# Ten more weight pieces of a decoder layer multiplied in split form, in another order

**Profiler page.** How to read it: one execution, slowest core, us unless ns; L and a number is a source line. 1 busy time by engine, 2 the same in 40 slices (tenths; PEclk the granted TensorE clock), 3 DMA queues, 4 the chain that set the end, 5 groups by cost and what they waited for, 6 DMA issues and landing times.

```text
span 151.5 us, 2492 instructions; the slowest of 8 cores (149.0 to 151.5 us)
## 1 busy us (share of the span) xinstructions
PE 145.2 (96%) x980; PEld 129.5 (85%) x980; DVE 79.8 (53%) x119; ACT 72.5 (48%) x154; POOL 17.7 (12%) x23
## 2 busy tenths in 40 slices
PE   5999999999999999999999999999998999999992
PEld 5579997989899869987998899889987997788861
DVE  0123028884336591864573386256048899813572
ACT  3130435626167855815671774184316999530110
POOL 2013000195030030003000200300400000000100
PEclk9999999999999999999999999999999999999999
DMA  4999999999999999999999999999999700000001
GB/s 105 165 279 375 316 319 342 364 328 318 329 346 361 334 341 359 333 325 337 329 332 351 344 324 320 352 326 341 321 324 350 277 17 2 0 0 0 4 0 69
DMA packets 7645, 39.26 MB, mean 259 GB/s; under 512 B 1233, under 2 KB 1489, under 8 KB 3538
## 3 DMA queue, kind: packets, MB, share of 16 engines
q1 hardware_dynamic: 7634, 39.10, 77.5%
HBM read 38.84 MB, written 0.26 MB: 258 GB/s over the span
## 4 chain that ended last, share of the span: by engine, by line
PE 75%; DMA 13%; ACT 4%; DVE 3%; issue 2%; SPq 1%; DVEq 0%; ACTq 0%
PE bank L430 31%; DMA ffn_w<-in_w_lora_b 8%; PE bank L464 8%; PE bank L456 8%; PE bank L458 7%; DMA raw<-in_weights 5%; PE bank L518 4%; PE bank L504 4%; PE bank L353 3%; PE bank L539 2%; ACT high L612 2%; PE bank L363 1%; PE bank L384 1%; ACT probs L631 1%; DVE ot_lo L768 1%
## 5 line engine op out<-in xcount | busy, mean ns | idle before, releaser
L744 DVE TENSOR_TENSOR low<-raw,high 128x1024 fp32r<-128x1024 f32 x32 | 39.4, 1256 | 17.9 <-ACT high L612 17.8
L612 ACT CAST high<-raw 128x1024 fp32r<-128x1024 f32 x32 | 32.4, 1046 | 11.0 <-DMA raw<-in_weights 7.1
L430 PE MATMUL bank<-ctx_raw,raw 128*128 128x128 f32 x256 | 32.6, 285 | 0.3 <-DMA raw<-in_weights 0.3
L430 PEld LDWEIGHTS bank<-ctx_raw,raw 128*128 128x128 f32 x256 | 31.6, 200 | 0.9 <-issue 0.5
L430 PE MATMUL bank<-cross_t,raw 128*128 128x128 f32 x256 | 30.1, 275 | 0.0
L430 PEld LDWEIGHTS bank<-cross_t,raw 128*128 128x128 f32 x256 | 29.5, 192 | 0.2
L335 POOL TENSOR_TENSOR bias<-bias,mask_add 128x512 f32<-128x512 f32 x8 | 11.2, 1406 | 64.3 <-DMA bias<-in_pos_bias 64.3
L631 ACT ACTIVATE probs<-probs,neg_max 128x128 f32<-128x128 f32 x32 | 12.5, 393 | 3.5 <-DVE neg_max L755 3.5
L456 PE MATMUL bank<-high,ctx_hi 128*128 128x512 f32 x32 | 14.1, 441 | 0.0
L458 PE MATMUL bank<-high,ctx_lo 128*128 128x512 f32 x32 | 12.6, 395 | 0.0
L456 PE MATMUL bank<-high,ot_hi 128*128 128x512 f32 x28 | 11.5, 412 | 0.2 <-DVE ot_lo L768 0.2
(11 more groups left out here) (125 smaller groups left out, 168.1 us busy)
## 6 DMA issues: line engine op xcount, KB each, us to landing
raw<-in_weights SPq DMA_DIRECT2D x31, 1024.0 KB, 17.4
bias<-in_pos_bias SPq DMA_DIRECT2D x8, 256.0 KB, 15.6
raw<-in_weights SPq DMA_DIRECT2D x2, 512.0 KB, 7.9
ffn_w<-in_w_base SPq DMA_DIRECT2D x1, 1024.0 KB, 18.3
qkv_w<-in_w_qkv SPq DMA_DIRECT2D x1, 768.0 KB, 7.7
ffn_w<-in_w_routed SPq DMA_DIRECT2D x1, 272.0 KB, 9.2
ctx_raw<-in_ctx_t SPq DMA_DIRECT2D x1, 256.0 KB, 2.8
x_rows<-in_x SPq DMA_DIRECT2D x1, 256.0 KB, 7.5
```

Source lines behind the costliest of these rows:

```text
L430: ins = pe.matmul(to[:, cols(head)], raw[s][:, C * c + P * head:C * c + P * (head + 1)], of[:, cols(c)], start=c == 0 and head == 0, stop= ...
L612: act.copy(high_part[n % HIGH_RING][:, at], raw[i % RAW_RING][:, at]).then_inc(hi_ready, 1)
L744: dve.tensor_tensor(low_part[s][:, at], raw[s][:, at], high_part[n % HIGH_RING][:, at].bitcast(F32), ALU.subtract).then_inc(lo_ready, 1)
```

**Timings so far.**

| | before |
|---|---|
| time, median of 3 runs | 152.49 us (152.43 to 152.54) |
| the profiled execution | 153.41 us, span of its slowest core 151.5 us |
| PE / PEld busy | 145.2 us (96%) / 129.5 us (85%) |
| DVE / ACT / POOL busy | 79.8 us (53%) / 72.5 us (48%) / 17.7 us (12%) |
| weights and other data moved | 39.26 MB, 259 GB/s over the span |
| largest share of the chain that ended last | PE 75%, DMA 13% |

**Task.**

```python
h   = x + attn_own(layernorm(x))                  # one head of 128, with biases bqkv and bo
q   = rmsnorm(layernorm(h)) * ln_weight @ w_q.T   # -> 32 heads x 128
k,v = ctx @ w_k.T, ctx @ w_v.T
s   = softmax(q @ k.T + position_bias, masked)
a   = layernorm(h) + (s @ v) @ w_out.T
y   = h + a
out = y + ffn(layernorm(y))                       # base product, top-2 of 8 experts, LoRA of rank 16
```

**Change tried.** K3 to K7, Q1 to Q3, Q5 and Q6 go from the native to the split form. A split K or Q piece comes out with the tokens on the partitions, so ScalarE copies it to one of two `taken` buffers, TensorE transposes it in four blocks into the `SPARE` bank (`turn`), and VectorE copies it to `kt` or `qt`. The pieces, and each engine's list, get another order. The eight fetches of the position bias are placed by `BIAS_AFTER`. K0 is fetched as one transfer. The given rows are no longer spread over the partitions by matmuls with ones: the biases and `ln_weight` are fetched as columns, the bias of V is added with the copy of the weighted sum, the output bias by a matmul into the same bank, and `ln_weight` is multiplied in the copy of the turned rows.

```diff
 PIECES = [
...
+    ("K", 0), ("K", 1), ("V", 0), ("K", 2), ("V", 1), ("Q", 0), ("Q", 1), ("Q", 2), ("Q", 3), ("K", 3), ("K", 4),
+    ("Q", 4), ("V", 2), ("K", 5), ("K", 6), ("K", 7), ("O", 0), ("O", 1), ("O", 2), ("Q", 5), ("V", 3), ("V", 4),
+    ("Q", 6), ("O", 3), ("V", 5), ("V", 6), ("Q", 7), ("O", 4), ("O", 5), ("V", 7), ("O", 6), ("O", 7),
 ]
-NATIVE = frozenset([("K", 0), ..., ("K", 7), ("Q", 0), ..., ("Q", 7)])
+NATIVE = frozenset([("K", 0), ("K", 1), ("K", 2), ("Q", 0), ("Q", 4), ("Q", 7)])
+TURNS = [piece for piece in SPLIT if piece[0] in "QK"]
+TURN = {piece: t for t, piece in enumerate(TURNS)}
-FFN_FROM = 25
+FFN_FROM = 24
+BIAS_AFTER = [5, 11, 9, 13, 14, 23, 23, 26]
 TENSOR_ORDER = [
-    ("warm_up", 6, False), ("given",), ("project", "K", 0, 0), ("warm_up", 5, True), ("own_rows",),
-    ("project", "K", 0, 1), ("own_qkv",), ...
+    ("warm_up", 12, False), ("project", "K", 0, 0), ("project", "K", 0, 1), ("own_rows",), ("warm_up", 0, True),
+    ("own_qkv",), ...
+    ("project", "Q", 1, 2), ("scores", 0), ("project", "Q", 2, 0), ("turn", "Q", 1), ("project", "Q", 2, 1), ...
 sync engine
-            sp.dma_start(given_row[:, :], given_rows[:, 2 * P:]).then_inc(given_loaded, 16)
             sp.dma_start(ctx_raw[:, :], ctx_t).then_inc(ctx_loaded, 16)
-            sp.dma_start(raw[0][:, 0:HALF_PIECE], weights[0][:, 0:HALF_PIECE]).then_inc(first_half_loaded, 16)
+            fetch(0)
             sp.dma_start(x_rows[:, :], x).then_inc(x_loaded, 16)
-            sp.dma_start(raw[0][:, HALF_PIECE:PIECE], weights[0][:, HALF_PIECE:PIECE]).then_inc(raw_loaded[0], 16)
-            for part in range(2): ... b_qk
+            for c in range(3): ... b_cols
...
+            for c in range(KC): ... ln_cols
+                for g in range(GROUPS):
+                    if BIAS_AFTER[g] == i:
+                        fetch_bias(g)
 tensor engine
-            def given_spread(): ...
+                pe.matmul(OUT[:, :], ones[0:1, :], b_o_row[:, :], start=True, stop=False)
+                pe.matmul(OUT[:, :], own_ot[:, :], wo[:, :], start=False, stop=True).then_inc(own_out_done, 1)
-                return PRODUCT_BANK[PRODUCT[kind, g] % PRODUCT_RING], ctx_s
+                return PRODUCT_BANK[PRODUCT[kind, g] % PRODUCT_RING], cross_s if kind == "Q" else ctx_s
+            def turn(kind, g):
+                t = TURN[kind, g]
+                pe.wait_ge(product_taken, PRODUCT[kind, g] + 1)
+                after(pe, turn_copied, t)
+                if t == 0:
+                    pe.wait_ge(cross_t_ready, 1)
+                turn_blocks(SPARE, taken[t % 2]).then_inc(turned, 1)
 scalar engine
+                for c in range(KC):
+                    ins = act.activation(cross_t[:, cols(c)], SPARE[:, cols(c)], ACT.Identity,
+                                         scale=ln_cols[:, c:c + 1])
+                    act.copy(cross_s[0][:, :], cross_t[:, :]).then_inc(cross_hi_ready, 1)
+                else:
+                    after(act, turned, TURN[kind, g] - 1)
+                    to = taken[TURN[kind, g] % 2]
 vector engine
+            def cross_rows():
+                dve.wait_ge(cross_hi_ready, 1)
+                dve.tensor_tensor(cross_s[1][:, :], cross_t[:, :], cross_s[0][:, :].bitcast(F32),
+                                  ALU.subtract).then_inc(cross_lo_ready, 1)
+            def turn(kind, g):
+                dve.wait_ge(turned, TURN[kind, g] + 1)
...
+                dve.tensor_copy(to[:, :], SPARE[:, :]).then_inc(turn_copied, 1)
 gpsimd
-            def biased(): ...
```

More of the change, by code:

```diff
@@ new lines @@
+    ("project", "Q", 1, 2), ("scores", 0), ("project", "Q", 2, 0), ("turn", "Q", 1), ("project", "Q", 2, 1),
+    ("project", "Q", 2, 2), ("scores", 1), ("project", "Q", 3, 0), ("turn", "Q", 2), ("turn_probs", 0),
+    ("project", "Q", 3, 1), ("project", "Q", 3, 2), ("weigh", 0), ("project", "K", 3, 0), ("turn", "Q", 3),
+    ("project", "K", 3, 1), ("project", "K", 3, 2), ("project", "K", 4, 0), ("turn", "K", 3), ("project", "K", 4, 1),
+    ("scores", 2), ("project", "K", 4, 2), ("project", "Q", 4, 0), ("turn", "K", 4), ("scores", 3), ("turn_probs", 1),
@@ new lines @@
+    ("project", "Q", 4, 1), ("weigh", 1), ("project", "V", 2, 0), ("scores", 4), ("turn_probs", 2),
+    ("project", "V", 2, 1), ("project", "V", 2, 2), ("project", "K", 5, 0), ("project", "K", 5, 1), ("turn_probs", 3),
+    ("weigh", 2), ("project", "K", 5, 2), ("project", "K", 6, 0), ("project", "K", 6, 1), ("turn", "K", 5),
+    ("turn_probs", 4), ("project", "K", 6, 2), ("project", "K", 7, 0), ("project", "K", 7, 1), ("turn", "K", 6),
[4 rows of a table added]
+    ("project", "V", 4, 0), ("scores", 5), ("weigh", 3), ("project", "V", 4, 1), ("project", "V", 4, 2),
@@ new lines @@
+    ("project", "Q", 6, 0), ("project", "Q", 6, 1), ("weigh", 4), ("project", "Q", 6, 2), ("project", "O", 3, 0),
+    ("turn_probs", 5), ("project", "O", 3, 1), ("turn", "Q", 6), ("project", "O", 3, 2), ("project", "V", 5, 0),
+    ("scores", 6), ("project", "V", 5, 1), ("project", "V", 5, 2), ("project", "V", 6, 0), ("weigh", 5),
+    ("project", "V", 6, 1), ("project", "V", 6, 2), ("project", "Q", 7, 0), ("project", "Q", 7, 1), ("turn_probs", 6),
+    ("project", "O", 4, 0), ("project", "O", 4, 1), ("scores", 7), ("weigh", 6), ("project", "O", 4, 2),
@@ L81 @@
+    ("project", "O", 5, 0), ("project", "O", 5, 1), ("project", "O", 5, 2), ("project", "V", 7, 0),
+    ("project", "V", 7, 1), ("project", "V", 7, 2), ("turn_probs", 7), ("project", "O", 6, 0), ("ffn_ones",),
+    ("weigh", 7), ("project", "O", 6, 1), ("project", "O", 6, 2), ("last",), ("ffn",),
 ]
 SCALAR_ORDER = [
-    ("ctx",), ("given",), ("own_rows",), ("take", "K", 0), ("own_qkv",), ("own_scores",), ("own_turn",),
-    ("high", 0, 0), ("high", 0, 1), ("own_weigh",), ("take", "K", 1), ("take", "V", 0), ("high", 1, 0),
@@ L85 @@
[L85 to L94, removed]
@@ L95 @@
-    ("high", 15, 0), ("take", "Q", 7), ("exp", 6), ("weigh", 5), ("high", 15, 1), ("ffn_ones",), ("exp", 7),
-    ("turn_probs", 6), ("weigh", 6), ("turn_probs", 7), ("weigh", 7), ("ffn",),
+    ("ctx",), ("take", "K", 0), ("own_rows",), ("own_qkv",), ("own_scores",), ("high", 0, 0), ("own_turn",),
+    ("high", 0, 1), ("take", "K", 1), ("own_weigh",), ("take", "V", 0), ("high", 1, 0), ("high", 1, 1),
+    ("take", "K", 2), ("cross_rows",), ("take", "V", 1), ("high", 2, 0), ("high", 2, 1), ("high", 3, 0),
@@ new lines @@
+    ("take", "Q", 0), ("high", 3, 1), ("take", "Q", 1), ("high", 4, 0), ("high", 4, 1), ("exp", 0), ("take", "Q", 2),
+    ("high", 5, 0), ("high", 5, 1), ("turn_probs", 0), ("high", 6, 0), ("high", 6, 1), ("take", "Q", 3), ("weigh", 0),
+    ("take", "K", 3), ("high", 7, 0), ("exp", 1), ("take", "K", 4), ("exp", 2), ("high", 7, 1), ("high", 8, 0),
+    ("turn_probs", 1), ("high", 8, 1), ("take", "Q", 4), ("exp", 3), ("weigh", 1), ("turn_probs", 2), ("high", 9, 0),
+    ("high", 9, 1), ("take", "V", 2), ("exp", 4), ("turn_probs", 3), ("high", 10, 0), ("take", "K", 5),
@@ new lines @@
+    ("high", 10, 1), ("high", 11, 0), ("turn_probs", 4), ("take", "K", 6), ("high", 11, 1), ("high", 12, 0),
+    ("high", 12, 1), ("take", "K", 7), ("high", 13, 0), ("high", 13, 1), ("weigh", 2), ("high", 14, 0),
+    ("high", 14, 1), ("high", 15, 0), ("high", 15, 1), ("high", 16, 0), ("high", 16, 1), ("high", 17, 0),
+    ("high", 17, 1), ("take", "Q", 5), ("high", 18, 0), ("high", 18, 1), ("take", "V", 3), ("high", 19, 0),
+    ("weigh", 3), ("high", 19, 1), ("take", "V", 4), ("exp", 5), ("weigh", 4), ("high", 20, 0), ("take", "Q", 6),
@@ L97 @@
+    ("turn_probs", 5), ("high", 20, 1), ("take", "V", 5), ("exp", 6), ("weigh", 5), ("high", 21, 0), ("take", "V", 6),
+    ("high", 21, 1), ("high", 22, 0), ("high", 22, 1), ("take", "Q", 7), ("turn_probs", 6), ("high", 23, 0),
+    ("high", 23, 1), ("high", 24, 0), ("weigh", 6), ("high", 24, 1), ("exp", 7), ("high", 25, 0), ("high", 25, 1),
+    ("take", "V", 7), ("turn_probs", 7), ("ffn_ones",), ("weigh", 7), ("ffn",),
 ]
@@ L104 @@
[L104 to L108, removed]
+    ("mask",), ("cross_norm",), ("hidden",), ("low", 1, 0), ("low", 1, 1), ("cross_rows",), ("low", 2, 0),
@@ new lines @@
+    ("low", 2, 1), ("low", 3, 0), ("low", 3, 1), ("scores", 0), ("turn", "Q", 1), ("low", 4, 0), ("normalise", 0),
+    ("low", 4, 1), ("turn", "Q", 2), ("low", 5, 0), ("low", 5, 1), ("low", 6, 0), ("weigh", 0), ("turn", "Q", 3),
+    ("low", 6, 1), ("scores", 1), ("turn", "K", 3), ("scores", 2), ("normalise", 1), ("low", 7, 0), ("turn", "K", 4),
+    ("scores", 3), ("normalise", 2), ("low", 7, 1), ("low", 8, 0), ("scores", 4), ("normalise", 3), ("weigh", 1),
+    ("low", 8, 1), ("low", 9, 0), ("normalise", 4), ("low", 9, 1), ("turn", "K", 5), ("low", 10, 0), ("low", 10, 1),
@@ new lines @@
+    ("low", 11, 0), ("turn", "K", 6), ("low", 11, 1), ("low", 12, 0), ("turn", "K", 7), ("low", 12, 1), ("weigh", 2),
```

(125 more changed lines are left out.)

87 lines of the change are left out of this document (27 added, 60 removed), and 7 rows, old and new, of tables (PIECES, TENSOR_ORDER).

**Predicted.** The prediction took TensorE to set the pace where the change acts. From 152.49 us it took 3.3 us of TensorE work and 0.5 us at the start, and added 1.3 us of new waits: 150.0 us, range 147.8 to 152.8.

**Outcome.** Run time went down by 2.6%.

The changed kernel takes 148.64 us (median), the kernel before beside it 152.46 us: a ratio of 0.9743, with a 95% interval of 0.9702 to 0.9785, so about 3.9 us less. The forecast was 150.0 us, between 147.8 and 152.8. In some executions part of the cores show a mean granted clock near 0.83 and the time is 162 to 172 us; every comparison here is of the others, which for the changed kernel took 148.01, 148.58 and 148.70 us.

What follows compares the result with a forecast made beforehand.

Steps and rivals of the forecast that it cites:

- ten K and Q pieces at 2.80 us in place of 3.57 us each: TensorE: ten pieces turned split save 7.7 us, their turns add 4.4 us; net 3.3 us less, all on the path.
- The start: K0 as one transfer, no warm-up matmuls, given rows no longer spread: 0.5 us gained.
- the ten warm-up matmuls of 2.1 us: After half of K0: said to cost 2.1 us on the path, against K0 starting only when its whole megabyte is in.
- The new waits: Waits for low parts and turned copies, as only five high buffers decouple the engines: 1.3 us more.
- Its load: VectorE, 38 to 128 us: 32 us added to 51.6 us makes 84 us, where TensorE would need about 87.
- The step from the load to waits: From VectorE's 84 us, about 96% full, to 1.3 us of new waits for low parts and turned copies.
- 30 of 30 us of one stretch: From 68 to 98 us, where the change acts: TensorE busy for all 30 us, so it sets the pace.
- The strongest counter-case: VectorE, taking its list in order, late by 0.5 us for ten turns and pieces: 5 us, 153.7 us; slower 0.18.

**Why the time fell by 3.9 us, where 2.5 us were forecast.**

The main cause is that TensorE has less work. The forecast counted ten K and Q pieces at 2.80 us in place of 3.57 us each, less ten turns of 0.44 us: 3.3 us. This step held. With the ten pieces put back to the native form, and the new order kept, the kernel took 0.9943 of the kernel before, where the full change takes 0.9743: 3.1 us of the 3.9 us are the split form's, give or take 0.9 us. The second cause, which the forecast did not have, is the new order: from K2 to the last O piece it is worth as much as the split form, 3.0 us each on the mean of the cores.

A native piece is 32 matmul records of 128 columns, each with its own weight load, 1.79 us for 16 of them, or 0.112 us each; a split one is twelve matmuls of 512 columns at 0.235 us. The Trainium skill, "TensorE: Matmul & The Clock Gate", section "LDWEIGHTS (loading the stationary operand)", gives a weight load as its columns over 1.2 GHz; an estimate from that is 107 ns for 128 columns. The 0.112 us agrees in size, and the weight loads were busy 129.5 us before and 119.0 us after. Whether the load or the float32 matmul itself sets the 0.112 us, no run here shows.

The start was forecast to gain 0.5 us. This step missed: with the old order and the native form, so that little but the new start is left of the change, the kernel took 1.0054 of the kernel before, 0.8 us more. The start does reach the first attention's products earlier (at 14.8 us in place of 16.1 us, the mean of eight cores), since the ten warm-up matmuls of 2.1 us are gone. But the output bias is now a matmul of one row into TensorE's bank, and that stands on the path: 1.05 us, where GpSimd used to add the bias beside TensorE. K2 begins at 26.6 us either way. The forecast went over the bias's new place and did not cost it. What makes the 0.8 us behind that point stays open; in that run the time from K2 to the last O piece is 1.2 us longer than in the kernel before. The weight stream is a candidate that no run tests: with the new start it carries 253 GB/s from 20 to 24 us, where it carried 346 GB/s, the means of eight cores.

The new waits were forecast at 1.3 us more, since VectorE would be some 96% full. Its load was forecast well: 84 us from 38 to 128 us, 83.5 us measured, 93% of these 90 us. The step from the load to waits missed, even in its sign: from K2 to the last O piece, the time above the sum of TensorE's work fell from 2.0 to 0.5 us. Two things lie in this. VectorE is close to the limit but not at it: the split form itself brought 0.3 us of new waits (0.5 us above the work, against 0.2 us with the new order and the native form), while ten further additions on VectorE, 7 us in all, cost 3.5 us in time and 4.1 us between K2 and the last O piece. And the kernel before had waits that the forecast took for none: reading the 30 of 30 us of one stretch, it left out that TensorE lost time in the neighbouring ones. VectorE waited there 6.8 us for the feed-forward weights. The chain that ended last ran through that wait, and on to a low part that TensorE needed (start us, us, what):

```profile
99.68 12.05 DMA ffn_w<-in_w_lora_b
111.84 0.45 DVE sums_sb L780
112.54 0.68 DVE ot_lo L768
113.22 1.14 DVE low L744
114.41 0.74 PE bank L464 x2
```

The new order of pieces, lists and fetches took this away. In the native form it is worth 1.1%, 1.7 us: 0.9943 against 1.0054. With it ScalarE waits for weights 3.5 us at most on any core, where it waits 6.0 to 20.6 us with the old order, and VectorE no longer waits for the feed-forward weights. With the ten pieces split, ScalarE's waits for weights are back at 7.9 to 12.1 us (4.8 to 12.7 us before the change), and no longer cost TensorE anything that the traces show. Which part of the new order does this isn't settled. It isn't the place of the late fetches alone: with the last two bias fetches and the feed-forward weights moved in the old order, that wait of VectorE fell from 7 to 0.4 us and the kernel took 1.0218 of the kernel before. Lists that don't fit can undo everything, though: with the ten pieces split in the old order, and the scores late in the lists, the bias fetches held up the fetch queue for 47.2 us (24.9 us before the change) and the kernel took 160.2 to 161.1 us. With other lists and bias places it took 153.0 and 153.2 us.

Step by step, then, the start cost 0.8 us, the order gave 1.7 us and the split form 3.1 us; these add up to the 3.9 us within rounding because each is the distance from one measured kernel to the next. The order shows less in the time (1.7 us) than from K2 to the last O piece (3.0 us), and the time is that of the slowest core. With the old order a late start hardly moved a core's end, with the new one it does: in the native form, a core at full granted clock began K2 at 24.9 us and ended at 146.4 us, one with a mean of 0.977 began at 28.6 us and ended at 149.8 us.

The forecast of 150.0 us was 1.4 us too high: the start came out 1.3 us worse than forecast, the split form 0.2 us worse, and the waits, with the order's gain counted as theirs, 3.0 us better. That the forecast came so near is partly luck: a gain at the start that did not come, and waits that did not come, stood against a gain of the order that was not in the sum.

The strongest counter-case was VectorE becoming the bottleneck. It did not, but by the extra additions above, where 7 us cost 4.1 us, it had about 3 us to go (an estimate).

**What to carry to other kernels.**

- When the pace-setting engine is 100% busy in a stretch, sum its work by the rows over a longer one, and compare: the 2.0 us between 108.3 us of work and 110.3 us of time were there to be read, and 1.5 us of them went away with the change. Then price each operation that the change moves onto that engine, also the one of a single row.
- In a queue taken in order, a transfer that waits for a buffer holds all weights behind it. Look up the fetch queue's own waits before lists are reordered, and expect that a wait taken away in a full stream can come back at whatever now lands later, as it did at V7's weights here.
- An engine at 93% is not the bottleneck yet, and has no room for more: here 7 us of extra work for it cost 4 us.

**What the runs showed of the hardware.**

- A matmul with a stationary operand of one row costs as much as a full one: ones (1 x 128) times a row of 512 in float32 took 1.05 us for its two records on the path, the 128-row product into the same bank 1.06 us (the chain shown with the result, L416 and L417).
- The clock granted to TensorE differed between cores of one execution in the stretch of K0, and moved the end. Core 0 of the changed kernel had 1.00 from 9 to 24 us, and took 3.6 us from its first K0 matmul to the turn behind K0; core 7 had 0.89 and took 5.3 us. Their spans are 144.0 and 146.2 us. A row of each:

```profile
9.00:24.00 15.00, 14.07 (x106) 12.24 (x105) 5.41 (x12) 4.91 (x10) 0.56 (x1) 1.00 0.96 311
```

  The row of core 7 is the first of the stretches shown with the result. Both had stood idle for about 2 us ahead of K0, waiting for its weights. The rows from 24 us on are at 1.00, the level of 2.4 GHz. The Trainium skill, "TensorE: Matmul & The Clock Gate", Part 1, says that the array's clock has two levels, 1.2 and 2.4 GHz, and goes by recent activity. The rows from 9 to 12 us agree for the changed kernel, where core 0 at 1.00 gets through 29 matmul records and core 1 at 0.50 through 16. In the kernel before, core 1 gets through 14 with 1.00 in its row, so there the pace, 0.235 us for each of K0's first 16 records and 0.112 us later, and the granted clock don't agree. The three rows in this order:

```profile
9.00:12.00 3.00, 3.00 (x29) 3.00 (x28) 1.58 (x4) 0.00 (x0) 0.56 (x1) 1.00 1.04 356
9.00:12.00 3.00, 3.00 (x16) 3.00 (x16) 1.58 (x4) 0.00 (x0) 0.56 (x1) 0.50 1.01 317
9.00:12.00 3.00, 3.00 (x14) 3.00 (x15) 1.62 (x4) 1.01 (x3) 1.19 (x2) 1.00 1.02 331
```

  Cores with a lower clock are more frequent with the new start: over three executions of the changed kernel 14 of 24 have a mean granted clock below 0.99, in the kernel before 28 of 136 over 17 executions. They end at 145.9 us on average in the changed kernel, the others at 144.5 us; in the kernel before both end at 149.8 to 149.9 us.
- With all eight cores fetching, the stream held 326 to 340 GB/s on the slowest core of every run in the stretches from 24 to 98 us, but for one of 317 GB/s with the new order in the native form.
